# Nine chunks instead of eight, with norm sums, shared results and row stores on ScalarE and new instruction orders

### What is the reference?

```python
def attention(q, k, v):               # per token: heads attend to heads, causal over heads
    scores = einsum('bsqd,bskd->bsqk', qh, kh) / sqrt(8)
    attn = softmax(where(tril(16, 16), scores, -1e18))
    return einsum('bsqk,bskd->bsqd', attn, vh)

def ffn(x):
    shared = (silu(x @ sw1) * (x @ sw3)) @ sw2
    logits = x @ router_w.T + experts_bias
    rw, sel = top_k(logits, 2); rw = softmax(rw)
    moe = sum over the two e in sel of rw_e * (silu(x @ w1[e]) * (x @ w3[e])) @ w2[e]
    return moe + shared

x = x + tanh(g_xattn) * attention(layernorm(x), ctx, ctx)
x = x + tanh(g_ffn) * ffn(layernorm(x))
```

### Which lines change?

Chunks: `TILE` becomes 4, 8, 8, 8, 8, 8, 8, 8, 4. The number of row blocks goes from 8 x 23 = 184 to 7 x 23 + 2 x 15 = 191, their pairs from 96 to 100. Accumulating gathers go from 96 to 104, plain ones from 32 to 24.

First norm: for the chunks in `BYACT` (all but the first) ACT sums `x` and then the squared deviations, one activation with an accumulator per tile and sum (`sums`), and one that turns sums into means (`means`); POOL's part shrinks from ten instructions to three (`inv_sums`). In the chunks of `TOGETHER` (first and last, and the first chunk's first norm) DVE combines its own statistics (`bn_aggr`) and POOL needs four. In the first chunk DVE normalises two of the four tiles.

Shared results: for the chunks in `SCALED` (the first seven) ACT writes the scaled shared result to `xo`, and POOL adds `x1` with one DMA per chunk (`plus`); the gathers and the `att` two chunks later wait for it.

Stores of rows are issued by ACT behind each `yr`, not by SP. `ADDED` grows to the odd diagonals up to 11, and the first chunk gets 3 and 5. Statistics have one buffer instead of two. The planner's table has three values for each unit, for three phases, and new costs; all lists are in a new order.

```diff
-    TILE = [8, 8, 8, 8, 8, 8, 8, 8]
+    TILE = [4, 8, 8, 8, 8, 8, 8, 8, 4]
...
-    SETS = [[0], [1], [2], [3], [4], [5], [6], [7]]
+    SETS = [[0], [1], [2], [3], [4], [5], [6], [7], [8]]
...
+    BYACT = [c for c in range(1, CHUNKS)]
+    TOGETHER = [0, CHUNKS - 1]
+    SCALED = range(CHUNKS - 2)
...
-    ADDED = [[g for g in range(1, 8, 2)] if c > 0 else [] for c in range(CHUNKS)]
+    ADDED = [[g for g in range(1, 12, 2)] if c > 0 else [3, 5] for c in range(CHUNKS)]
...
-               ("pool", "inv1"): 1.3, ("pool", "inv2"): -0.8, ("pool", "scatter"): 2.5, ("pool", "gather"): 5.8,
+               ("pool", "inv1"): [3.2, 2.2, 1.0], ("pool", "inv2"): [0.9, 2.5, -0.1], ("pool", "scatter"): [3.7, -0.2, 1.4], ("pool", "gather"): [2.9, 7.9, 15.4], ("pool", "plus"): [5.8, 3.4, 5.6],
...
-            def store(i):
-                u, r, w = RPAIRS[i]
-                sp.wait_ge(s["yev"], i + 1)
-                sp.dma_start(rows_out[u][r * P:(r + w) * P].rearrange("(b p) d -> p b d", p=P), yr[:, i % YR, 0:w])\
-                    .then_inc(s_ys[i % YR], 16)
...
+                if together(w, c):
+                    pool.wait_ge(s[f"mv{w}"], tiles_to(c, TOGETHER if w else FIRST_HERE))
+                    nc.gpsimd.tensor_scalar(ve[:, tiles], mv[w][:, tiles, 1], EPS, None, ALU.add).then_inc(s["inv"], 1)
+                    nc.gpsimd.tensor_scalar(nmean[:, tiles], mv[w][:, tiles, 0], -1.0, None, ALU.mult).then_inc(s["inv"], 1)
+                    steps = 2
...
+            def inv_sums(n, c):
+                buf, tiles = c % 2, slice(0, TILE[c])
+                at = sum(TILE[a] for a in range(c + 1) if a in BYACT)
+                pool.wait_ge(s["dev"], at)
+                if c > 0:
+                    need(pool, s["xn0"], OFF[c - 1])
+                nc.gpsimd.tensor_scalar(ve[:, tiles], dev[:, tiles], 1.0 / D, EPS, ALU.mult, ALU.add).then_inc(s["vsum"], 1)
+                pool.wait_ge(s["vsum"], sum(a in BYACT for a in range(c + 1)))
+                nc.gpsimd.tensor_tensor(rstd[0][:, buf, tiles], ve[:, tiles], mhalf[:, tiles], ALU.pow).then_inc(s["rstd"], 1)
+                pool.wait_ge(s["rstd"], n + 1)
+                nc.gpsimd.tensor_tensor(shift[0][:, buf, tiles], neg[:, tiles], rstd[0][:, buf, tiles], ALU.mult)\
+                    .then_inc(s["shift0"], 1)
...
+            def plus(c):
+                pool.wait_ge(s["sh"], OFF[c + 1] // 2)
+                pool.wait_ge(s["x1"], c + 1)
+                need(pool, s["plus"], 16 * c)
+                nc.gpsimd.dma_start(xo[:, c % XO, 0:TILE[c]], x1[:, c % 2, 0:TILE[c]], accum_op=ALU.add)\
+                    .then_inc(s["plus"], 16)
...
+                    elif c in SCALED:
+                        pool.wait_ge(s["plus"], 16 * (c + 1))
...
+            def sums(c, k, q):
+                h = c % 2
+                past = sum(TILE[a] for a in range(c) if a in BYACT)
+                for t in range(2 * q, 2 * q + 2):
+                    if k == 0:
+                        act.wait_ge(s_in[h], 16 * (c // 2 + 1))
+                        need(act, s["neg"], sum(a in BYACT for a in range(c)))
+                        need(act, s["total"], past + t - 1)
+                        nc.scalar.activation(passing[:, 0, t % 2], xt[:, h, t], ACT.Copy, accum_out=total[:, t:t + 1])\
+                            .then_inc(s["total"], 1)
+                    else:
+                        act.wait_ge(s["neg"], sum(a in BYACT for a in range(c + 1)))
+                        need(act, s["shift0"], c)
+                        need(act, s["dev"], past + t - 1)
+                        nc.scalar.activation(passing[:, 1, t % 2], xt[:, h, t], ACT.Square, bias=neg[:, t:t + 1],
+                                             accum_out=dev[:, t:t + 1]).then_inc(s["dev"], 1)
...
+            def shared(j):
+                c, t = SPAIRS[j]
+                if j == 0:
+                    act.wait_ge(s["tanh"], 1)
+                act.wait_ge(s["y"], PLACE["S", j] + 1)
...
+                nc.scalar.activation(xo[:, c % XO, t:t + 2], tiled(ps_y[:, 0:2 * D], 2), ACT.Copy, scale=tg[:, 1:2])\
+                    .then_inc(s["sh"], 1)
+
+            def store(i):
+                u, r, w = RPAIRS[i]
+                act.wait_ge(s["yev"], i + 1)
+                act.dma_start(rows_out[u][r * P:(r + w) * P].rearrange("(b p) d -> p b d", p=P), yr[:, i % YR, 0:w])\
+                    .then_inc(s_ys[i % YR], 16)
```

More of the change, by code:

```diff
@@ L48, in gated_attention_moe, with tiles_to, together @@
     GROUP = 4
+    BYACT = [c for c in range(1, CHUNKS)]
+    TOGETHER = [0, CHUNKS - 1]
+    SCALED = range(CHUNKS - 2)
+    def tiles_to(c, some):
+        return sum(TILE[a] for a in range(c + 1) if a in some)
+    FIRST_HERE = [c for c in range(CHUNKS) if c not in BYACT]
+    def together(w, c):
+        return c in TOGETHER if w else c in FIRST_HERE
     XG, YR, WR, XN, XO, XT, PR, PV = 4, 6, 8, 3, 4, 1, 3, 6
@@ L88, in planned @@
     def planned():
-        URG = {("sp", "load"): 5.1, ("sp", "result"): 5.7, ("sp", "fetch"): 5.5, ("sp", "rows"): 0.5, ("sp", "store"): 4.5,
-               ("dve", "ln1a"): 5.8, ("dve", "scores"): 6.8, ("dve", "values"): 1.9, ("dve", "sum"): 4.0, ("dve", "chain"): 5.0, ("dve", "eo"): -1.0, ("dve", "xo"): 2.2, ("dve", "mix"): 4.4,
-               ("pool", "inv1"): 1.3, ("pool", "inv2"): -0.8, ("pool", "scatter"): 2.5, ("pool", "gather"): 5.8,
-               ("act", "ln1b"): 4.8, ("act", "exp"): 4.9, ("act", "chain"): -0.3, ("act", "again"): 5.4, ("act", "sil"): 3.2, ("act", "xrT"): 2.8, ("act", "yr"): 2.3,
-               ("pe", "sums"): 3.1, ("pe", "chain"): 2.0, ("pe", "turn"): 4.0, ("pe", "upR"): 6.6, ("pe", "upS"): 6.3, ("pe", "down"): 6.1}
@@ L95, in planned @@
+        AHEAD = {'sil': 0.4, 'eo': 0.1, 'upR': 0.2, 'inv2': 0.2, 'scatter': 2.5, 'down': 0.1, 'xo': 0.1, 'upS': 0.6, 'scores': 0.4, 'gather': 2.5, 'rows': 0.6, 'fetch': 2.5, 'chain': 0.6, 'sums': 2.5, 'plus': 1.2, 'inv1': 2.5, 'store': 0.8, 'sum': 0.4, 'ln1s': 0.1, 'ln1b': 1.6, 'yr': 2.5}
+        PHASES = (140.0, 480.0)
         HOP = .15
-        SLACK = 1.0
+        SLOWED = {"pv": 1.3, "qk": .4, "sub": .4}
+        TABLE = 1.28
         def diagonal(c, g):
@@ L145, in planned @@
                 if g in SUMMED[c]:
-                    put("pe", "sums", ("SUM", c, g), n * WIDTH[g] * .00166 + .14,
+                    put("pe", "sums", ("SUM", c, g), n * WIDTH[g] * (.0033 if c == 0 and g < 2 else .00166) + .14,
                         waits(("add", c, g + 1) if g + 1 in ADDED[c] else ("pv", c, g), ("att", c - 1) if c else None,
@@ L206, in planned @@
                 ([(("result", c - XO), 3.5)] if c >= XO else []))
+        ready = {}
         def begin(engine, key, deps):
+            if key not in ready:
+                if not all(k in ends for k, _ in deps):
+                    return None
+                ready[key] = max((ends[k] + lag for k, lag in deps), default=0.)
+            at = max(free.get(engine, 0.), ready[key])
             if key[0] in ("upR", "upS") and len(seq) >= 2:
-                deps = deps + waits(("eo", len(seq) - 2))
-            at = free.get(engine, 0.)
-            for k, lag in deps:
-                if k not in ends:
+                past = ("eo", len(seq) - 2)
+                if past not in ends:
                     return None
-                at = max(at, ends[k] + lag)
+                at = max(at, ends[past] + HOP)
             return at
@@ L233, in planned @@
             streams[engine, name].pop(0)
+            if key[0] == "scatter":
+                dur += QUAD * SLOWED.get(order.get("dve", [("", 0)])[-1][0], 0.)
             ends[key] = free[engine] = at + dur
+            if key[0] == "exp":
+                free[engine] += TABLE
             if key[0] in ("upR", "upS"):
@@ L912, in _ @@
                     gated(unit[1])
+                elif unit[0] == "store":
+                    store(unit[1])
+                elif unit[0] == "xo":
+                    shared(unit[1])
+                elif unit[0] == "ln1s":
+                    sums(*unit[1:])
+                elif unit[0] == "neg":
+                    means(unit[1])
                 elif unit[0] == "xrT":
```

147 lines of the change are left out of this document (97 added, 50 removed).

### What does the profiler show before the change?

One profiled execution on the slowest core, in us unless ns is written; L12 is line 12 of the kernel. 1 busy time (PEld: TensorE's weight loads), 2 busy tenths in 40 slices (PEclk: granted clock), 3 DMA queues, 4 the chain that ended last, 5 costly groups with the idle time before them and its releaser, 6 DMA issues.

```text
span 657.5 us, 12740 instructions
## 1 busy us (share of the span) xinstructions
PE 499.6 (76%) x3625; PEld 451.6 (69%) x3625; DVE 508.4 (77%) x999; ACT 269.6 (41%) x658; POOL 438.7 (67%) x466
## 2 busy tenths in 40 slices
PE   0028384699899989798887989998589999989910
PEld 0005262599789888698677978886588888979910
DVE  3999889799999999689966999999589874412301
ACT  2020450175527542457127642763064627344410
POOL 5000538525708788888888788879888887787444
PEclk9999585799899989799978999999799999999965
DMA  7950123463658577757297568945576768599722
GB/s 241 222 66 0 65 57 111 144 195 110 202 153 258 111 197 186 200 133 198 84 269 197 118 198 236 240 122 166 134 200 135 226 168 228 139 270 284 236 80 68
DMA packets 109457, 109.30 MB, mean 166 GB/s; under 512 B 10312, under 2 KB 80208, under 8 KB 109392
## 3 DMA queue, kind: packets, MB, share of 16 engines
q1 hardware_dynamic: 90160, 91.64, 49.2%
q0 software_dynamic: 18944, 16.86, 12.9%
q10 hardware_dynamic: 288, 0.00, 0.0%
HBM read 80.71 MB, written 29.84 MB: 168 GB/s over the span
## 4 chain that ended last, share of the span: by engine, by line
POOL 38%; PE 22%; DVE 14%; issue 12%; DMA 7%; ACT 6%; SPq 2%; POOLq 0%; DVEq 0%; ACTq 0%
POOL rows_in L570 18%; POOL xo L602 11%; PE ps_g L998 7%; PE ps_o L941 5%; PE ps_y L1025 4%; DVE prod L653 3%; POOL pv L594 3%; ACT xn L851 3%; PE ps_g L985 3%; DVE sc L658 2%; POOL rstd L544 2%; DMA rows_out<-yr 2%; DVE pv L685 2%; DMA xr<-rows_in 1%; PE ps_o L954 1%
## 5 line engine op out<-in xcount | busy, mean ns | idle before, releaser
L570 POOL DMA_INDIRECT rows_in<-xn,idx x128 | 182.1, 1422 | 40.9 <-issue 40.9
L998 PE MATMUL ps_g<-xrT,wq 128*128 128x128 f32 x1472 | 188.9, 284 | 1.9 <-ACT xrT L897 1.9
L998 PEld LDWEIGHTS ps_g<-xrT,wq 128*128 128x128 f32 x1472 | 180.9, 200 | 2.1 <-ACT xrT L897 2.1
L602 POOL DMA_INDIRECT xo<-rows_out,idx x96 | 153.8, 1602 | 29.1 <-issue 28.1
L794 DVE TENSOR_TENSOR eo<-sil,ps_g 128x512 f32<-128x512 f32 (+1 forms) x128 | 84.3, 664 | 90.0 <-ACT sil L889 83.9
L1025 PE MATMUL ps_y<-w2s,eo 128*128 (+1 forms) x992 | 136.1, 280 | 18.8 <-DVE eo L794 11.1
L1025 PEld LDWEIGHTS ps_y<-w2s,eo 128*128 128x128 f32 x992 | 125.2, 195 | 29.4 <-issue 23.6
L941 PE MATMUL ps_o<-pv,ident 128*128 128x512 f32 (+15 forms) x400 | 96.0, 394 | 46.2 <-DVE pv L685 36.0
L889 ACT ACTIVATE sil<-ps_g 128x512 f32<-128x512 f32 (+1 forms) x128 | 74.2, 585 | 96.3 <-PE ps_g L998 55.4
L941 PEld LDWEIGHTS ps_o<-pv,ident 128*128 128x128 f32 x400 | 64.3, 195 | 69.5 <-issue 56.9
L653 DVE TENSOR_TENSOR prod<-xn,ct 128x1024 f32<-128x1024 f32 (+15 forms) x128 | 90.7, 714 | 2.8 <-ACT xn L851 2.8
(11 more groups left out here) (87 smaller groups left out, 418.6 us busy)
## 6 DMA issues: line engine op xcount, KB each, us to landing
wq<-wall SPq DMA_DIRECT2D x184, 256.0 KB, 3.8
rows_out<-yr SPq DMA_DIRECT2D x88, 128.0 KB, 3.5
xr<-rows_in SPq DMA_DIRECT2D x40, 258.0 KB, 3.8
xt<-in_x SPq DMA_DIRECT2D x8, 512.0 KB, 4.8
ct<-in_ctx SPq DMA_DIRECT2D x8, 512.0 KB, 6.0
out<-xo SPq DMA_DIRECT2D x8, 512.0 KB
rows_in<-empty SPq DMA_DIRECT2D x2, 1483.5 KB, 20.8
wall<-in_L_ffn_w SPq DMA_DIRECT2D x2, 1024.0 KB, 12.2
```

Of the source, the lines that this page charges most:

```text
L570: pool.indirect_dma_start(rows_in[u % RI], bass.IndirectOffsetOnAxis(ap=idx[:, u % 3, k * TT + t:k * TT + t + 1], axis=0), xn2[:, c % XN, ...
L602: pool.indirect_dma_start(xo[:, c % XO, t], None, rows_out[u], bass.IndirectOffsetOnAxis(ap=idx[:, u % 3, at:at + 1], axis=0), compute_op= ...
L998: last = nc.tensor.matmul(ps_g[n % 2][:, q // HC, q % HC, a * P:(a + 1) * P], wq[:, b % WR, q * P:(q + 1) * P], xrT[:, i % 3, a * P:(a + 1 ...
```

### How fast was the old version?

| | |
|---|---|
| time, median of 3 runs | 676.18 us (662.02, 676.18, 677.23) |
| time of the profiled execution | 659.36 us |
| its span, first to last instruction | 657.5 us |
| granted TensorE clock, mean | 0.924 |
| busy: PE, DVE, ACT, POOL | 76%, 77%, 41%, 67% |

### What did the forecast say?

It took DVE and POOL, waiting for each other in turn, as the bound. Chunk 3's scatter at 254.5, four turns of 69.1 to 530.9 and an end of 118.8 gave 649.7, plus 1.9 outside the span 651, said as 650 us; range 624 to 678.

### Faster or slower?

The kernel now needs 3.6% less time.

The changed kernel takes 634.0 us (median of 4 runs, 631.01 to 636.48), the kernel before 669.1 beside it (658.57 to 677.23). The ratio is 0.964, 95% interval 0.953 to 0.974: clearly faster. The forecast of 650 lay in the right direction, and the range held the time, but the gain is more than twice the 1.4% that was forecast. The profiled execution took 631.01 us, its span is 628.9 (657.5 before).

What follows compares the result with a forecast made beforehand.

Steps and rivals of the forecast that it cites:

- turn: Distance between the first scatters of two successive chunks on POOL; forecast 69.1 us against 70.7 before.
- S: Time of a chunk's 16 scatters on POOL, including standing under DVE; forecast 26.5 us, between 24.8 and 30.5.
- rest: POOL's turn without S: norms, adding DMA, gathers, pauses, index copy; forecast 42.6 us against 40.6 before.
- 11 through by 16.5 us after the first: Scatters done when DVE's value products begin; the others were to take five sevenths of 19.7 or five sixths of 10.0.
- DVE now meets the exponent's latency there: Between subtraction and value products, with the widest products moved away: a microsecond or two without products.
- 4.96 and 1.81: Times in us of two scatters in the same place of successive turns, at 307.34 and 382.37, before the change.
- a late exponent: No-gain rival: ACT's sums at double price delay the exponent 7.7 us a turn, 4 covered; 661 to 665 us, chance 0.13.
- if DVE waits for the exponent in every turn: One of the signs listed as showing the prediction wrong; no size given.
- DVE sets it: Start, up to chunk 3's scatter: DVE bounds it; forecast 254.5 us against 257.3 before.
- one more routing chain costs, say, 5: Start: assumed cost of the added chunk, 5 us (0 to 10), against three chunks saving 2.6 each.
- The faster one: Rival: S of 21, DVE takes the turn over at 63 us; 627 us, range 620 to 641, chance 0.22.
- The slower one: Rival: every turn like that starting at 291.80, S 35.3, turn 77.9; 687 us, range 672 to 690, chance 0.15.

Runs made afterwards that it cites:

- b_order: The kernel before with the next chunk's three widest products moved behind the value products in DVE's list; 658.5 us, ratio 0.984.
- b_actbreak: The kernel before with ACT's first-norm sums for chunks 3 to 7 and one-element DVE memsets behind 12 value products and four products per chunk; 640.7 us.
- a_dvenorm: The changed kernel with the first norm of chunks 1 to 8 back on DVE and POOL, no sums on ACT; 657.7 us, ratio 1.001.
- a_dvexo: The changed kernel with DVE again scaling the shared results and adding x1, without POOL's adding DMA; 632.9 us, ratio 0.962.
- b_nine: The kernel before with nine chunks, first and last of four tiles, and nothing else; 672.5 us, ratio 0.994.
- b_break2: The kernel before with one-element DVE memsets behind the first 12 value products and first four products of each chunk; 634.1 us, ratio 0.966.
- a_pause: The changed kernel with small unused additions on POOL between a chunk's scatters, 57 in all; 643.4 us, ratio 0.977.
- a_spstore: The changed kernel with the stores of rows issued by SP again; 639.5 us, ratio 0.972.

### Why was the prediction right, and where it was not?

*What bounds the kernel.* The picture of two engines that wait for each other in turn held, and so did the split of a turn into S and a rest. Two experiments that shortened POOL's part by other means than the memsets got a wait for DVE's statistics in return, 5.30 us in b_order and 1.95 in b_actbreak.

*S.* This is the term that was mis-sized: 26.5 us forecast (24.8 to 30.5), 21.5 measured. The step that failed is "11 through by 16.5 us after the first. Five sevenths of 19.7 or five sixths of 10.0 remain." 12 to 14 were through in 16.9 to 18.8 us, near enough; but the remaining two to four took 2 to 5 us, not 8 to 14, since they no longer stand. I had seen that "DVE now meets the exponent's latency there" and counted it as time without products. What it does, by the count of boundaries, is to let scatters in for the next 8 us. The two rows I had for one place, 4.96 and 1.81, were not a spread to take a share of but two states, refused and passed (the second late, 13 us after DVE's last idle moment).

*The rest.* 42.6 forecast, 44.8 measured. The first norm's part took up to 3.5 and not 2.4, the second with its pause 6.3 to 7.7 and not 5.8, eight gathers about 16 and not 14.75. The first norm's part and the first gathers stand under value products here; why the second norm is longer stays open. `plus` cost 1.08 and its issue of 0.3, not 1.9. So the turn is 66.3 and not 69.1: 5.0 less for S, 2.2 more for the rest.

*DVE.* I had it lose 2.6 us a chunk; its busy time is the same, 507.4. The parts are there (a_dvenorm and a_dvexo give back 11.9 and 9.8), but the new adds cost 11.5 (38.1 against 26.6 in their group) and the ninth chunk 11.4 (b_nine), which I had counted only at the start.

*ACT.* The price of a sum held: `Copy` 299 ns or `Square` 394, and 190 for reading the accumulator, 0.49 and 0.58 us. POOL doesn't wait at the second norm (357.81), so a late exponent cost nothing there; that rival is out. One of the signs of being wrong did come, "if DVE waits for the exponent in every turn": some 2 us in eight chunks. It meant the reverse of what it was listed for, since the wait lets scatters in.

*Start, middle, end.* Chunk 3's scatter 247.8 instead of 254.5, turns 66.3 instead of 69.1, the end 116.0 instead of 118.8. 6.7 us at the start, 11.3 in the four turns and 2.8 at the end are the 20.8 between the forecast and the measured span. The middle is S, less what the rest took back. The start is not S alone: "DVE sets it" held in the main, and up to chunk 3 POOL waits long for DVE ahead of scatters and second norms (though b_break2's memsets do win 5.4 us there):

```profile
120.13 0.36 POOL L626 TENSOR_TENSOR idx<-pos,zeroi 128x8 int32<-128x8 int32 x2 [16.20 <-DVE pos L873]
180.28 0.37 POOL L626 TENSOR_TENSOR idx<-pos,zeroi 128x8 int32<-128x8 int32 x2 [11.63 <-DVE pos L873]
224.27 0.21 POOL L581 TENSOR_TENSOR msum<-stats 128x8 f32<-128x8 f32 x1 [16.07 <-DVE stats L715]
```

DVE works 220.0 of the 247.8 us up to chunk 3's scatter, before 230.7 of 257.3: it has 10.7 us less to do and idles as long. The step that was off there is "one more routing chain costs, say, 5". How much of the 6.7 us is DVE's work and how much S isn't told: variants with the same work for DVE in the same order reach this scatter at 251.7 (a_pause) to 254.7 us (a_spstore). At the end PE is as full as forecast: from 545 to 600 us, length of the stretch, busy time of PE, PEld, DVE, ACT and POOL, granted clock, DMA share and GB/s:

```profile
545.00:600.00 55.00, 54.60 (x492) 54.13 (x491) 18.59 (x48) 26.96 (x73) 44.56 (x40) 1.00 0.97 265
```

*The rivals.* The faster one had S right (21) and the turn wrong: POOL's rest, not DVE's 63, makes it 66.3. The slower one, every turn like that at 291.80, has it backwards: such turns come where DVE does not wait (nor does it in the turn at 367.67, whose scatters passed), and the change makes it wait in nearly each chunk. The time, 634.0, lies below the forecast's own 641 to 668 and among the times given to the faster rival, 620 to 641; that the range held it is owed to the room left for a rival whose turn was wrong, so it is in part luck. The Trainium skill's page "SBUF — State Buffer" (section "SBUF: two separate sides") says that who starts first has the shared port for the whole instruction. Where DVE is first, every trace here agrees within one instruction: a scatter that begins under one with two SBUF operands never got in before its end. It doesn't say that the port can stay with DVE over a row of instructions, as the 4.96 us over four of them show. So the prediction read its two rows the wrong way round: 1.81, the rest of one product and 0.91, is what that rule gives, and 4.96 goes beyond it. Where the scatter is first, no trace shows DVE held: in the changed kernel 81 such instructions that begin while a scatter runs take at most 2% longer than others of their shape.
